# Second attention of a fused two-layer kernel: where a projection slot stands in the scalar and vector engines' order

**Trace summary.** How to read it: one execution, slowest core, us unless ns; L and a number is a source line. 1 busy time by engine, 2 the same in 40 slices (tenths; PEclk the granted TensorE clock), 3 DMA queues, 4 the chain that set the end, 5 groups by cost and what they waited for, 6 DMA issues and landing times.

```text
span 2088.5 us, 62943 instructions
## 1 busy us (share of the span) xinstructions
PE 1859.6 (89%) x28767; PEld 1097.7 (53%) x28767; DVE 1813.1 (87%) x1870; ACT 1627.0 (78%) x1679; POOL 33.5 (2%) x49
## 2 busy tenths in 40 slices
PE   2878888857959999999999999999999999999985
PEld 0322222224545666666666666666666666666663
DVE  7888888636779999989999999998999999999966
ACT  1756666645649999989899998898999989899960
POOL 1120000000000000000000000000000000000000
PEclk7689999978979999999999999999999999999997
DMA  4000000020100000000000000000000000000000
GB/s 158 1 1 1 1 1 1 1 49 15 52 1 2 3 3 3 3 2 2 3 3 3 3 3 2 3 3 2 3 3 2 3 2 3 3 3 3 3 2 11
DMA packets 12554, 18.80 MB, mean 9 GB/s; under 512 B 5362, under 2 KB 10004, under 8 KB 12156
## 3 DMA queue, kind: packets, MB, share of 16 engines
q1 hardware_dynamic: 11736, 13.89, 2.2%
q10 hardware_dynamic: 548, 0.83, 0.1%
HBM read 14.19 MB, written 0.52 MB: 7 GB/s over the span
## 4 chain that ended last, share of the span: by engine, by line
PE 62%; DVE 23%; ACT 10%; issue 4%; DMA 1%; ACTq 0%; POOL 0%; DVEq 0%; POOLq 0%
PE S L1163 20%; PE A L1180 8%; PE A L1184 7%; PE A L1182 7%; PE A L907 4%; DVE probs L1384 4%; PE A L943 4%; DVE xhat L1699 4%; DVE arena L1696 4%; ACT arena L792 3%; ACT arena L797 3%; DVE arena L1679 2%; DVE arena L1691 2%; PE S L1093 1%; PE A L1137 1%
## 5 line engine op out<-in xcount | busy, mean ns | idle before, releaser
L1163 PE MATMUL S<-arena 64*128 64x512 f16 x4896 | 600.9, 378 | 2.4 <-DVE arena L1679 1.4
L1696 DVE SCALAR_TENSOR_TENSOR arena<-arena 128x2048 f16<-128x2048 f32 x204 | 467.6, 2292 | 78.8 <-ACT arena L797 78.5
L1180 PEld LDWEIGHTS A<-arena 128*128 128x128 bf16 x4896 | 443.0, 98 | 140.2 <-issue 89.2
L1180 PE MATMUL A<-arena 128*128 128x65 f16 x4896 | 479.5, 193 | 9.7 <-DVE xhat L1699 6.4
L1182 PE MATMUL A<-arena 128*128 128x64 f16 x4896 | 476.6, 192 | 0.0
L792 ACT ACTIVATE arena<-S 128x1024 f32<-128x1024 f32 x408 | 396.4, 1025 | 92.0 <-PE S L1163 91.9
L1182 PEld LDWEIGHTS A<-arena 128*128 128x128 bf16 x4896 | 447.7, 98 | 0.0
L797 ACT ACTIVATE arena<-arena 128x2048 f32<-128x2048 f32 x204 | 390.1, 1912 | 6.5
L1163 PEld LDWEIGHTS S<-arena 64*128 64x128 f16 x4896 | 200.1, 94 | 268.7 <-issue 43.7
L1184 PE MATMUL A<-arena 128*128 128x65 f16 x3264 | 317.1, 194 | 0.0
L1184 PE MATMUL A<-arena,xhat 128*128 128x65 f16 x3264 | 317.0, 194 | 0.0
(11 more groups left out here) (236 smaller groups left out, 2436.3 us busy)
## 6 DMA issues: line engine op xcount, KB each, us to landing
arena<-in_ctx_t SPq DMA_DIRECT2D x1, 3328.0 KB, 13.5
arena<-in_ew SPq DMA_DIRECT2D x16, 193.0 KB, 2.4
arena<-in_w SPq DMA_DIRECT2D x1, 1024.0 KB, 8.1
probs<-in_w ACTq DMA_DIRECT2D x1, 576.0 KB, 5.0
xres<-in_x SPq DMA_DIRECT2D x1, 512.0 KB, 5.8
arena<-in_w SPq DMA_DIRECT2D x1, 512.0 KB, 8.4
arena<-in_wo SPq DMA_DIRECT2D x1, 512.0 KB, 3.8
arena<-in_we SPq DMA_DIRECT2D x1, 512.0 KB, 4.6
```

What stands on the lines that cost most here:

```text
L1163: last = nc.tensor.matmul(S4[:, 2 * half + a, :], k[rows, keys], q[rows, p % 2, n], start=(i == 0), stop=(i == 2))
L1180: nc.tensor.matmul(o, p_hi, v1[:, t, a, D1:VW], start=(t == 0 and q % 3 == 0 and a == 0), stop=False, skip_group_check=True)
L1696: nc.vector.scalar_tensor_tensor(out=plow1[g % 2], in0=w, scalar=EXP_LO, in1=hi, op0=ALU.max, op1=ALU.subtract).then_inc(low_done, 1)
```

**Old kernel.**

| what | value |
| --- | --- |
| median of three runs | 2089.94 us |
| time of the profiled execution | 2090.28 us, span 2088.5 us |
| TensorE matmuls (PE) busy | 1859.6 us (89%) |
| VectorE (DVE) busy | 1813.1 us (87%) |
| ScalarE (ACT) busy | 1627.0 us (78%) |
| from 740 to 840 us of the span: PE, DVE, ACT busy | 97.21, 94.71, 90.55 us; PE clock 1.00 |
| VectorE passes of `low1`: L1696, L1699 | 2292 and 2293 ns each |

**Task.**

```python
lat = layernorm(latents, ln_l_w, ln_l_b)
ctx = layernorm(context, ln_c_w, ln_c_b)
q = (lat @ Wq).reshape(b, n, H, D).transpose(0, 2, 1, 3)
kv = ctx @ Wkv
k, v = jnp.split(kv, 2, axis=-1)
...
attn = jnp.einsum('bhnd,bhsd->bhns', q, k) * scale
attn = jnp.clip(attn, -11.0, 11.0)
attn = jax.nn.softmax(attn, axis=-1)
out = jnp.einsum('bhns,bhsd->bhnd', attn, v)
```

**Patch.** In iteration g of their loops, ScalarE and VectorE handle the slot of group g - 1 ahead of their own passes on group g, instead of behind them. On VectorE the slot also comes ahead of the output step of a finished pair. TensorE's order is untouched.

```diff
@@ scalar engine @@
             for g in range(GROUPS):
-                exp1(g)
                 for n in slots_at.get(g - 1, ()):
                     evacuate1(n)
+                exp1(g)
@@ vector engine @@
             for g in range(GROUPS):
+                for n in slots_at.get(g - 1, ()):
+                    low_half(n)
                 low1(g)
                 if g and g % KT == 0:
                     output1(g // KT - 1)
-                for n in slots_at.get(g - 1, ()):
-                    low_half(n)
```

**Predicted.** TensorE, 97% busy in the second attention, was taken to bound the loop. Even slots added 476 us and odd ones 20 us: 2586 us at full clock, 2716 us at clock 0.80; the middle, 2650 us, range 2570 to 2750 us.

**After the run.** Run time went up by 22.7%.

The changed kernel took 2564.34 us (median of four runs, 2563.26 to 2565.0), against 2089.7 us for the kernel before (2088.45 to 2094.43). The ratio is 1.2269, with a 95% interval of 1.2251 to 1.2287: 475 us slower. Its profiled execution has a span of 2562.8 us, against 2088.5.

The account below looks back on a forecast made before the run.

Parts of the forecast that it names:

- Direction and mechanism: Second attention's loop: ScalarE stands still until the projection is done, TensorE cannot run ahead; slower 98%, faster 1%.
- The new cycle: Two groups with a slot at an even group: 9.27 us instead of 6.61, times 179 slots 476 us.
- The odd slots: 17 slots at odd groups: each waits about 1.2 us behind the long exponential, 20 us together.
- The clock: TensorE work in the 179 longer cycles: at granted clock 0.80, 0.72 us more each, 130 us, hence 2716 us.
- The range: Whole kernel: 2570 to 2750 us around the predicted 2650 us.
- full-clock sum: Whole kernel at full clock: 476 us for even groups and 20 us for odd ones added, 2586 us.

**Why the prediction was right and wrong.**

**The main cause of the outcome.** ScalarE executes in order. The change put a slot's evacuation in front of the Relu on the next group, while TensorE makes that slot's projection only after the second half of that group's scores and the values of the group before. So the Relu, whose scores had been ready for 2.75 us, waited behind an evacuation without data, and the next scores waited for the Relu. A cycle of two groups went from 6.64 to 9.35 us on average. Two runs show it: with the changed order kept and the projection issued ahead of the values, the kernel took 2281.72 us; issued ahead of the scores too, 2091.87 us, against 2564.34 us for the change and 2089.7 us before.

**Direction and mechanism: right.** The prediction said that ScalarE would stand still until the projection was made and that TensorE could not run ahead, with 98% on slower. ScalarE's idle time in front of an evacuation at an even group is about 3.1 us in the trace after, and TensorE waited 179 times for the Relu before it could go on with the next scores.

**The new cycle: right.** It was summed as 9.27 us. The trace after gives 9.32: exponential 1.93, second half of the scores with its handoff 0.86 (summed as 0.70), values 1.57, projection 0.66, handoff 0.02 (summed as 0.16), evacuation 0.50, Relu and long exponential 3.78. The extra 2.66 us a cycle measured 2.71.

**The odd slots: wrong in sign.** The prediction added 20 us for the 17 slots at an odd group (14 of queries, 3 of values), with a wait of 1.2 us each, as if they cost nothing before. Such a query evacuation before the change, then one after it:

```profile
1098.49 0.60 ACT L770 ACTIVATE arena<-A 128x512 f16<-128x512 f32 x1 [1.53 <-PE A L830]
1270.35 0.60 ACT L770 ACTIVATE arena<-A 128x512 f16<-128x512 f32 x1 [1.17 <-PE A L830]
```

The wait of 1.2 us came as forecast, but in the kernel before ScalarE already waited 1.5 us for each query projection. That projection could begin only once VectorE had read the neighbouring slot out of the shared PSUM bank: TensorE waited for this in front of all 14 queries, 16.4 us in sum. The 34 cycles around these slots grew by 80.8 us; at 2.71 us each they would have grown by 92. So the odd slots gave back 11 us. With VectorE's half of the change alone, the same 34 cycles shrank by 27 us: the earlier low half frees the bank sooner, and ScalarE's waits for a query projection fell to 0.6 us at most. At full clock the prediction's sum was 2586 us, against the measured 2564: this term was 31 us too high, and the 179 cycles, at 2.66 instead of 2.71, 9 us too low.

**The clock: the step that failed.** The prediction took a stretch between the attentions, with TensorE busy for 37.12 of 52 us and a mean granted clock of 0.80, as the likely state of the slower loop. It priced that at 130 us and put half of it into the 2650 us. In the kernel after the loop ran at full clock throughout. A window of its trace, from the first slots to the last (length, busy time of PE, PEld, DVE, ACT, POOL, clock, DMA share, GB/s):

```profile
640.00:2330.00 1690.00, 1267.02 (x22738) 762.23 (x22735) 1148.66 (x776) 1105.19 (x1089) 0.00 (x0) 1.00 0.01 2
```

TensorE was busy for 75% of 1690 us at a clock of 1.00. What the mean of 0.80 hid is seen when the kernel before is read in windows of 10 us around that stretch:

```profile
440.00:450.00 10.00, 0.00 (x0) 0.00 (x0) 6.13 (x22) 1.49 (x2) 0.00 (x0) 0.64 0.14 34
450.00:460.00 10.00, 1.21 (x6) 1.22 (x7) 9.14 (x37) 0.21 (x1) 0.77 (x4) 0.50 0.89 218
460.00:470.00 10.00, 8.81 (x26) 5.85 (x25) 4.34 (x14) 1.01 (x1) 0.00 (x0) 0.50 0.00 0
470.00:480.00 10.00, 1.37 (x3) 0.29 (x2) 9.56 (x18) 6.25 (x5) 0.00 (x0) 0.67 0.00 0
480.00:490.00 10.00, 7.32 (x26) 5.26 (x27) 4.30 (x8) 4.41 (x5) 0.00 (x0) 0.50 0.01 2
490.00:500.00 10.00, 9.42 (x30) 5.07 (x29) 2.51 (x3) 4.01 (x4) 0.20 (x1) 0.80 0.08 20
500.00:510.00 10.00, 8.87 (x44) 5.72 (x43) 8.50 (x14) 7.08 (x8) 0.20 (x1) 1.00 0.11 25
```

From 440 to 450 us TensorE did nothing, and from 470 to 480 it worked 1.37 us. The mean clock was 0.64 and 0.67 in these windows and 0.50 (1.2 GHz) in the ones behind them. It was 1.00 (2.4 GHz) in the window from 500 us, after TensorE had worked through the windows from 480 us. So 0.80 was a mean of two levels after long idle stretches, not the clock of an engine that is 70% busy. The Trainium skill, in "TensorE: Matmul & The Clock Gate" (Part 1: The HAM clock gate), names these two levels, 1.2 and 2.4 GHz, and the windows here agree. In the kernel after TensorE never waited longer than 1.7 us at a time in the loop. Its most frequent wait (sum, times, longest):

```profile
PE S L1163 <- ACT arena L792: 291.3, 179, 1.7
```

**The range.** 2570 to 2750 us missed 2564 by 6 us at its lower end. Two terms did it. The clock raised the centre by 64 us for a slowdown that did not come. And the lower end left only 16 us below the full-clock sum of 2586, which was 22 us too high, mainly by the odd slots.

**What to carry to other kernels.**

When a consumer is moved forward in an in-order queue, find where its producer stands in the other engine's queue at that moment: everything behind the consumer waits until then, even if its data are ready. Move the producer with it or leave both; here the same consumer order cost 475 us with the old producer order and 2 us with a producer issued one step earlier. And read a mean clock in short windows before pricing a stretch by it. The busy share alone did not tell the clock here: 75% busy with waits of at most 1.7 us went with 1.00, and 71% busy behind long idle stretches with 0.80.

**What the runs showed of the hardware.**

With ScalarE's half of the change alone (2647.68 us) the clock did fall inside the loop. Windows of 1 us at one of its slots at an odd group, with the columns as above:

```profile
1300.00:1301.00 1.00, 0.00 (x0) 0.00 (x0) 1.00 (x1) 0.00 (x0) 0.00 (x0) 1.00 0.00 0
1301.00:1302.00 1.00, 0.04 (x1) 0.04 (x2) 0.90 (x2) 0.00 (x0) 0.00 (x0) 0.68 0.00 0
1302.00:1303.00 1.00, 1.00 (x3) 0.23 (x3) 0.00 (x0) 0.00 (x0) 0.00 (x0) 0.50 0.00 0
...
1308.00:1309.00 1.00, 1.00 (x34) 1.00 (x32) 1.00 (x1) 0.00 (x0) 0.00 (x0) 0.91 0.00 0
```

TensorE stood still for 2.5 us (it waited until 1301.96), the clock fell to half before it resumed, and it was back at 0.91 in the window from 1308 us. The kernel has 17 such waits of 2.5 us, one for each slot at an odd group, and behind every one of them the clock was at half for a while (the lowest mean of a window of 10 us there is 0.66 to 0.89, against 1.00 elsewhere in the loop). In the full change, with waits of up to 1.7 us, it stayed at full. In the kernel whose projections are issued ahead of the scores, TensorE waited three times for 2.3 to 2.4 us, and the clock fell behind one of these waits (a mean of 0.83 from 1340 to 1350 us).

The slower clock is the smaller part of the 84 us that ScalarE's half alone loses at these slots against the full change. Around a query slot the two cycles take 25.1 to 25.7 us. The shortest have a projection still at full clock (its three matmuls took 0.82 us), the longest one at half clock (1.46 us). In the full change the same two cycles take 20.4 us. So of some 5 us a slot about 0.6 us comes and goes with the clock of the projection. The rest is mainly the longer chain, from VectorE's low half over the projection to the evacuation; what the half clock costs in the shortest of them is not separated.
